# A prefetch hint on the closing branch of the loops of all five engines

## The chip, the cores and the metric

The kernel runs on one core of one Trainium2 chip. The core has five engines, each with an instruction stream of its own: TensorE (PE, its weight loads as PEld), VectorE (DVE), ScalarE (ACT), GpSimd (POOL) and SyncE (SP, which only issues transfers here). They wait for each other through semaphores. The metric is the device time of one execution in microseconds (us).

## The reference

One layer of a network on u, 2 x 2048 rows of 512 numbers. The rows are normalized, and then two branches run on the same normalized rows and are added to u:

```
xn = layernorm(u)
# branch 1: a state-space block
z, x, B, C, dt = split(xn @ in_proj_w)           # 512 -> 1024, 1024, 64, 64, 16
x  = silu(causal_conv1d(x, conv_weight, conv_bias))
B, C = elu(B) + 1, elu(C) + 1
a  = exp(-softplus(dt + dt_bias) * exp(A_log))
y  = ssd_chunked(C, B, x, a) + D * x              # 16 heads, a state carried along the sequence
y  = rmsnorm(y) * norm_scale * silu(z)
attn = y @ out_proj_w
# branch 2: a gated feed-forward block of width 2048, with Walsh-Hadamard transforms
h  = fwht(xn * SU_ug)
h  = silu(h @ W_gate.T * s_gate) * (h @ W_up.T * s_up)
ffn = fwht(h * SU_dp) @ W_down.T * s_down
out = u + attn + ffn
```

## The kernel before

A first part (0 to some 160 us) loads the weights, folds the transforms and scales into them and splits each into two 16-bit halves, a high and a low one. From then on every product is three matmuls (high x high, high x low, low x high).

The second part runs over 16 blocks of 256 rows. Each engine has its list of steps for a block, written out by hand as strings (`PE_STEPS`, `DVE_STEPS` and so on), and a Python function `body(i)` that emits the block's instructions in that order. What is emitted stands in a loop of the chip, whose counter sets the values that the semaphore waits compare with. Nothing else orders the engines: each runs its own list as fast as its waits let it.

- TensorE: one loop of 8 passes, two blocks in each pass (`body(j * 2)` and `body(j * 2 + 1)`), closed by a branch at line 1010. The steps of a block begin with `bc` (24 matmuls of 144 columns), `xp0` and `xp1` (24 of 256 columns each), `F0` (48 of them, two groups), the transposes `qk`, the sums `cs` and `F1`, and end with `O0`, `D13`, `D14`, `st11`, `D15` and `O1`, whose 24 matmuls of 512 columns are the output products. `F0` to `F15` are the feed-forward block's first products, `D0` to `D15` its second.
- VectorE: block 0 written out, then a loop of 7 passes (line 1358), then a loop of 8 (line 1361), one block in each pass.
- ScalarE (line 1151) and GpSimd (line 1158): loops of 16 passes.
- SyncE: block 0 written out, then a loop of 14 passes (line 883), then the last block.

Where one block goes over into the next, TensorE's first wait is the one of `bc` for `xT_loaded`: the normalized rows of the new block, which SyncE has moved by four transposing transfers (`turn_x`, lines 265 and 266) after VectorE and ScalarE have made them. In every second block TensorE's loop closes there, in between `O1` and the next `bc`. In the others the same steps follow each other within the pass, without a branch.

Of the kernel before, what the change touches and what calls it, by code (L numbers as in the profile page):

```python
# [24 lines left out]
NBLK = SEQ // TB  # L25
NBLOCKS = BATCH * NBLK
# [82 lines left out]
def kind(step):  # L109
    return step.rstrip("0123456789")  # L110


def index(step):
    return [int(c) for c in step[len(kind(step)):]]
# [8 lines left out]
def filled(step):  # L123

    return RING.index(step) + 1


def emptied(step):

    return READ[RING_READER[kind(step)]].index(step) + 1  # L130
# [10 lines left out]
def program(nc, u, in_w, conv_w, conv_b, a_log, dt_bias, d_param, norm_scale, out_w,  # L141
# [10 lines left out]
    with ctx:  # L152
# [108 lines left out]
        def turn_x(sp, i):  # L261
            for j in range(NT):
                sp.wait_ge(x_split, (i + 1) * NT + j + 1)
                sp.sem_inc(turns, 1)
                sp.dma_start(xnT[:, :, 0, j * P:(j + 1) * P], x_hi[:, j, :], transpose=True).then_inc(xT_loaded, 16)
                sp.dma_start(xnT[:, :, 1, j * P:(j + 1) * P], x_lo[j], transpose=True).then_inc(xT_loaded, 16)
# [520 lines left out]
        def by_tile(ap):  # L787

            return ap.rearrange("p (a d) -> p a d", d=P)
# [34 lines left out]
        def bcast(ap, n):  # L824
            return ap.unsqueeze(len(ap.shape)).to_broadcast(list(ap.shape) + [n])

        @block.sync
        def _(sp):
            sp.wait_ge(prepared, 5)

            def body(i, following, first=False):
                for s in SP_STEPS:
                    k, at = kind(s), index(s)
                    if k == "store":
                        if not first:
                            sp.wait_ge(out_ready, i * NT)
                            sp.dma_start(out_v[i - 1], res[:, :, :]).then_inc(out_stored, 16)
                    elif k == "bw":
                        sp.wait_ge(act_emptied, (i + 1) * NR_ACT + emptied("cs"))
                        sp.dma_start(cs_dram.rearrange("c h t -> h c t"), csT[:, :, :]).then_inc(cs_stored, 16)  # L840
                    elif k == "bd":
                        c, q = at
                        if c == 0 and q == 0:
                            sp.wait_ge(cs_stored, (i + 1) * 16)
                        if c == 0 and q == 2:
                            sp.wait_ge(out_stored, (i + 1) * 16)
                        if c == 1 and q < 2:
                            sp.wait_ge(ring_filled, (i + 1) * NR + filled(f"itr0{q}"))
                        sp.dma_start(M[q][:, :, :], cs_dram[c, 4 * q:4 * q + 4, :].unsqueeze(0).to_broadcast([P, 4, P])).then_inc(cs_spread[q], 16)
                    elif k == "xin":  # L850
                        sp.wait_ge(v_turned[2], (i + 1) * 2 * 16)
                        sp.sem_inc(turns, 1)
                        sp.wait_ge(v_turned[3], (i + 1) * 2 * 16)
                        sp.dma_start(xin[:, :, :], x_v[following]).then_inc(x_loaded, 16)
                    elif k == "res":
                        sp.wait_ge(ring_filled, (i + 1) * NR + filled("itr11"))
                        sp.dma_start(res[:, :, :], x_v[i]).then_inc(res_loaded, 16)
                    elif k == "td":
                        n = at[0]
                        if n == 0 and not first:  # L860
                            for c in range(NT):
                                sp.wait_ge(yT_loaded[c], i * 4 * 16)
                                sp.sem_inc(turns, 1)
                        sp.wait_ge(v_split, i * 4 + n + 1)
                        sp.sem_inc(turns, 1)
                        for u, src in enumerate((v_hi[n % 2], v_lo[n % 2])):
                            sp.dma_start(v16[:, 2 * n:2 * n + 2, :, u, :].rearrange("p c t d -> p (c t) d"), src, transpose=True).then_inc(v_turned[n], 16)
                    elif k == "yd":
                        c, hf = at
                        sp.wait_ge(y_split, i * 4 + 2 * c + hf + 1)  # L870
                        sp.sem_inc(turns, 1)
                        for u, src in enumerate((y_hi[c][hf], y_lo[c][hf])):
                            sp.dma_start(yT[c][:, 4 * hf:4 * hf + 4, u, :], src, transpose=True).then_inc(yT_loaded[c], 16)  # L873
                    elif k == "xd":
                        sp.wait_ge(ug_filled, (i + 2) * KF)
                        sp.sem_inc(turns, 1)
                        sp.wait_ge(ring_filled, (i + 1) * NR + max(filled("xp3"), filled("z11")))
                        sp.sem_inc(turns, 1)
                        turn_x(sp, i)

            sp.sem_inc(out_stored, 16)
            body(0, 1, first=True)
            with sp.Fori(0, NBLOCKS - 2) as f:
                body(f + 1, f + 2)
            body(NBLOCKS - 1, 0)
            sp.wait_ge(out_ready, NBLOCKS * NT)
            sp.dma_start(out_v[NBLOCKS - 1], res[:, :, :]).then_inc(out_stored, 16)
            sp.wait_ge(x_loaded, 16 * (NBLOCKS + 1))
            sp.wait_ge(out_stored, 16 * (NBLOCKS + 1))
            sp.wait_ge(xT_loaded, 4 * 16 * (NBLOCKS + 1))  # L890

        @block.tensor
        def _(pe):
# [113 lines left out]
                                 first=False, last=not down_closes(c)).then_inc(acc_filled, 1)  # L1007

            pe.sem_inc(ring_filled, NR)
            with pe.Fori(0, NBLOCKS // 2) as j:  # L1010
                body(j * 2)
                body(j * 2 + 1)

        @block.scalar
        def _(act):
# [132 lines left out]
                        act.wait_ge(dve_emptied, (i + 1) * NR_DVE + emptied("itr11"))  # L1148
                        high_xn(act, i, at[0])

            with act.Fori(0, NBLOCKS) as j:
                body(j)

        @block.gpsimd
        def _(pool):
            pool.sem_inc(vd_ready, 4)
            pool.wait_ge(prepared, 5)
            with pool.Fori(0, NBLOCKS) as i:
                for s in POOL_STEPS:
                    k, at = kind(s), index(s)  # L1160
                    if k == "vw":
                        c, hf = at
                        pool.wait_ge(act_emptied, (i + 1) * NR_ACT + emptied("cs"))
                        if c == 0 and hf == 0:
                            for q in range(4):
                                pool.wait_ge(v_turned[q], (i + 1) * 2 * 16)

                        n = 2 * c + hf
                        pool.wait_ge(vw_ready, (i + 1) * 4 + n)
                        if n == 0:  # L1170
                            pool.wait_ge(dve_emptied, i * NR_DVE + emptied("int11"))
                        else:
                            pool.wait_ge(dve_emptied, (i + 1) * NR_DVE + emptied(f"int{(n - 1) // 2}{(n - 1) % 2}"))
                        pool.tensor_tensor(by_tile(vd[:, :]), v16[:, 4 * hf:4 * hf + 4, c, 0, :], v16[:, 4 * hf:4 * hf + 4, c, 1, :], ALU.add)  # L1174
                        pool.drain()
                        vh = vd[:, :].rearrange("p (h d) -> p h d", d=HD)
                        pool.tensor_tensor(vw32[:, :].rearrange("p (h d) -> p h d", d=HD), vh,
                                           bcast(dec3[:, 1, c, 8 * hf:8 * hf + 8], HD), ALU.mult)
                        pool.tensor_tensor(vh, vh, bcast(row3[:, 2, 8 * hf:8 * hf + 8], HD), ALU.mult).then_inc(vd_ready, 1)
                    elif k == "sd":  # L1180
                        c, hf = at
                        n = 2 * c + hf
                        pool.wait_ge(act_emptied, (i + 1) * NR_ACT + emptied("cs"))
                        pool.wait_ge(state_ready, (i + 1) * 4 + n - 1)
                        half = state[:, hf * 512:(hf + 1) * 512].rearrange("p (h d) -> p h d", d=HD)
                        pool.tensor_tensor(half, half, bcast(dec3[:, 2, c, 8 * hf:8 * hf + 8], HD), ALU.mult).then_inc(state_faded, 1)  # L1186

        @block.vector
        def _(dve):
# [165 lines left out]
            nc.vector.memset(q_low[:, :, :], 0.0)  # L1355
            start_sequence()
            body(0, first=True)
            with dve.Fori(0, NBLK - 1) as j:
                body(j + 1)
            start_sequence()  # L1360
            with dve.Fori(0, NBLK) as j:
                body(j + NBLK)
            final_sum(NBLOCKS)

# [23 lines left out]
```

## Time and profile before

| | |
|---|---|
| runs before | median 1885.15 us of 3 (1884.44 to 1885.6) |
| span of the profiled execution, first to last instruction | 1883.3 us |
| TensorE busy | 1808.6 us, 96% |
| VectorE busy | 1387.9 us, 74% |
| ScalarE busy | 1228.6 us, 65% |
| GpSimd busy | 308.9 us, 16% |
| mean granted TensorE clock | 0.991 |

The profiler records one execution. It gives the span from the first to the last instruction; the time of a run holds a little more around it. An engine's busy time counts its compute instructions; register instructions, branches and semaphore instructions are listed with their line, but not counted. [...] The engines' code is loaded by transfers as well: the DMA queues of the kind "instruction" are these.

### The profile page before, as it was taken

The page shows a single profiled execution, that of the slowest core. Times are in us where ns is not written, and L with a number is a line of the kernel's source. Part 1 is how long each engine was busy: PE and PEld are TensorE (multiplying, and loading weights), DVE is VectorE, ACT ScalarE, POOL GpSimd, SP SyncE. Part 2 cuts the span into 40 slices and gives each one's busy share as a digit, 9 for nine tenths or more (in the row PEclk, how much of TensorE's full clock was granted, in tenths as well). Part 3 has the DMA queues.
Part 4 walks back from the last instruction along what each step waited for, and adds up shares of the span by engine and source line. Part 5 has one row for each costly group of instructions (what it writes and reads, how often), then busy time and mean ns, then how long its engine had stood idle before and what let it go on. Part 6 is the DMA issues. An engine that isn't in the chain of part 4 may idle for free.

```text
span 1883.3 us, 40159 instructions
## 1 busy us (share of the span) xinstructions
PE 1808.6 (96%) x13745; PEld 1244.5 (66%) x13746; DVE 1387.9 (74%) x2859; ACT 1228.6 (65%) x2583; POOL 308.9 (16%) x270
## 2 busy tenths in 40 slices
PE   5779999999999999999999999999999999999998
PEld 2346767576776767576766768677675757666674
DVE  6986867768585877758585877858686786848686
ACT  7957848476665848566574848556583857658483
POOL 0000202112030202103030211203020211203020
PEclk9989999999999999999999999999999999999999
DMA  8212122221312222121312222121312312131222
GB/s 320 71 65 57 47 57 80 46 71 34 79 43 75 62 57 79 32 71 44 81 46 58 79 46 74 37 72 46 88 49 57 79 32 82 34 80 46 61 75 57
DMA packets 217544, 125.60 MB, mean 67 GB/s; under 512 B 179662, under 2 KB 180790, under 8 KB 216886
## 3 DMA queue, kind: packets, MB, share of 16 engines
q1 hardware_dynamic: 216870, 122.30, 24.0%
q8 instruction: 129, 2.11, 0.5%
q10 hardware_dynamic: 528, 1.05, 0.2%
q14 instruction: 17, 0.14, 0.0%
HBM read 72.18 MB, written 8.65 MB: 43 GB/s over the span
## 4 chain that ended last, share of the span: by engine, by line
PE 80%; DVE 10%; issue 3%; DVEq 2%; SPq 2%; ACT 1%; DMA 1%; ACTq 0%
PE bank L912 78%; SPq L873 1%; DVE pair L228 1%; DVE pair L230 1%; DVEq L1287 1%; DVE wi L666 1%; DVEq L1312 1%; DVE v L1289 1%; DVE Mx L1271 1%; DVE wug L624 1%; PE bank L728 0%; PE bank L732 0%; DMA wi<-n_L_attn_out_proj_w_dram 0%; PE bank L729 0%; DVE pair L223 0%
## 5 line engine op out<-in xcount | busy, mean ns | idle before, releaser
L912 PE MATMUL bank<-pair,wug 128*128 128x256 f16 x6144 | 699.8, 273 | 0.0
L912 PEld LDWEIGHTS bank<-pair,wug 128*128 128x128 f16 x6144 | 596.3, 98 | 90.3 <-issue 3.4
L912 PE MATMUL bank<-wd,h 128*128 128x512 f16 x1536 | 360.4, 379 | 1.8 <-DVE h L1244 1.6
L1186 POOL TENSOR_TENSOR state<-state,dec 128x512 f32<-128x512 f32 x64 | 80.0, 1260 | 1104.1 <-ACT neg L1101 830.7
L1233 DVE SCALAR_TENSOR_TENSOR pair<-pair,conv 128x256 f32<-128x256 f32 x384 | 180.1, 513 | 105.5 <-ACT pair L1049 94.8
L912 PEld LDWEIGHTS bank<-wd,h 128*128 128x128 f16 x1536 | 148.0, 98 | 165.4 <-DVE h L1244 5.1
L912 PE MATMUL bank<-wi,pair 128*128 128x512 f16 (+1 forms) x1152 | 200.3, 328 | 3.6 <-DVEq L1346 3.0
L912 PE MATMUL bank<-pair,wi 128*128 128x256 f16 x1536 | 183.8, 282 | 18.9 <-issue 18.9
L912 PEld LDWEIGHTS bank<-pair,wi 128*128 128x128 f16 x1536 | 154.7, 101 | 41.9 <-issue 20.1
L1115 ACT ACTIVATE Mx<-Mx,cs_own 128x128 f32<-128x128 f32 x512 | 162.2, 387 | 6.3 <-DMA Mx<-cs_rows 5.9
L912 PEld LDWEIGHTS bank<-wi,pair 128*128 128x128 f16 x1152 | 99.6, 98 | 100.0 <-DVEq L1346 3.8
L1174 POOL TENSOR_TENSOR pair<-v 128x512 f32<-128x512 f16 x64 | 86.7, 1354 | 426.3 <-DMA v<-pair 377.1
L1266 DVE TENSOR_TENSOR Mx<-Mx,Gm 128x512 f32<-128x512 f32 x128 | 111.6, 872 | 38.4 <-ACT Mx L1119 24.4
L1064 ACT ACTIVATE pair<-bank,gate_scale 128x256 f32<-128x256 f32 x128 | 60.4, 472 | 75.9 <-PE bank L912 54.8
L1093 ACT ACTIVATE stateK<-state 128x512 f16<-128x512 f32 x64 | 39.7, 620 | 82.5 <-DVE state L1298 82.5
L1064 ACT ACTIVATE tg<-bank,gate_scale 128x256 f32<-128x256 f32 x128 | 59.9, 468 | 50.8 <-PE bank L912 49.0
L1298 DVE SCALAR_TENSOR_TENSOR state<-bank,state 128x512 f32<-128x512 f32 x64 | 43.8, 684 | 63.8 <-PE bank L912 63.8
L1240 DVE SCALAR_TENSOR_TENSOR tg<-tg,h_scale,bank 128x256 f32<-128x256 f32 x128 | 60.8, 475 | 40.1 <-ACT tg L1064 34.2
L1271 DVE TENSOR_TENSOR Mx<-Mx 128x512 f16<-128x512 f32 x96 | 78.3, 815 | 10.8 <-ACT Mx L1130 9.1
L1119 ACT ACTIVATE Mx<-Mx 128x512 f32<-128x512 f32 x128 | 80.6, 630 | 8.1
L912 PE MATMUL bank<-wo,yT 128*128 128x512 f16 x384 | 85.5, 379 | 0.0
L912 PE MATMUL bank<-wo,Mx 128*128 128x512 f16 x384 | 85.5, 379 | 0.0
(253 smaller groups left out, 2716.0 us busy)
## 6 DMA issues: line engine op xcount, KB each, us to landing
Mx<-cs_rows SPq DMA_DIRECT2D x128, 256.0 KB, 3.6
pair<-in_L_attn_u_dram SPq DMA_DIRECT2D x17, 512.0 KB, 3.3
Mx<-in_L_attn_u_dram SPq DMA_DIRECT2D x16, 512.0 KB, 3.6
out_dram<-Mx SPq DMA_DIRECT2D x16, 512.0 KB, 2.8
big<-in_L_ffn_W_down_dram SPq DMA_DIRECT2D x2, 2048.0 KB, 16.8
wug<-in_L_attn_in_proj_w_dram SPq DMA_DIRECT2D x2, 2048.0 KB, 12.6
pair<-in_L_ffn_W_gate_dram SPq DMA_DIRECT2D x4, 1024.0 KB, 5.3
pair<-in_L_ffn_W_up_dram SPq DMA_DIRECT2D x3, 1024.0 KB, 15.5
```

Of the source, the lines that this page charges most:

```text
L912: ins = nc.tensor.matmul(out, lhsT, rhs, start=first and n == 0, stop=last and n == len(pairs) - 1)
L1064: nc.scalar.activation(tg[c % 2][:, :], ug[c % 2][:, 0:TB], ACT.Silu, scale=gate_scale[:, c:c + 1]).then_inc(gate_ready, 1)
L1093: nc.scalar.activation(stateK[:, hf * 512:(hf + 1) * 512], state[:, hf * 512:(hf + 1) * 512], ACT.Copy, scale=1.0 / LOW).then_inc(state_hi ...
L1115: nc.scalar.activation(M[q][:, n, :], M[q][:, n, :], ACT.Relu, scale=-1.0, bias=cs_own[:, c, 4 * q + n:4 * q + n + 1])
L1119: nc.scalar.activation(M[q][:, :, :], M[q][:, :, :], ACT.Exp, scale=-1.0).then_inc(M_exp, 1)
L1174: pool.tensor_tensor(by_tile(vd[:, :]), v16[:, 4 * hf:4 * hf + 4, c, 0, :], v16[:, 4 * hf:4 * hf + 4, c, 1, :], ALU.add)
L1186: pool.tensor_tensor(half, half, bcast(dec3[:, 2, c, 8 * hf:8 * hf + 8], HD), ALU.mult).then_inc(state_faded, 1)
L1233: ins = nc.vector.scalar_tensor_tensor(cv[n % 2][:, c, :], x[:, c, j:j + TB], conv[:, CX * j + t:CX * j + t + 1], cv[n % 2][:, c, :], ALU. ...
L1240: nc.vector.scalar_tensor_tensor(tg[c % 2][:, :], tg[c % 2][:, :], h_scale[:, c:c + 1], ug[c % 2][:, TB:2 * TB], ALU.mult, ALU.mult).then_ ...
L1266: nc.vector.tensor_tensor(M[q][:, :, :], M[q][:, :, :], Gm[:, c, :].unsqueeze(1).to_broadcast([P, 4, P]), ALU.mult).then_inc(M_whole, 1)
L1271: nc.vector.tensor_tensor(M_lo[q], M[q][:, :, :], M_hi[q], ALU.subtract).then_inc(M_ready, 1)
L1298: nc.vector.scalar_tensor_tensor(half, o[:, :], 1.0 / PEAK, half, ALU.mult, ALU.add).then_inc(dve_emptied, 1)
```

## The change

In all six loops the call that opens the loop gets `hint_back_edge=True` (and the engine is named in it, where it was the engine's own method before). The body of the loops and all else stay as they are.

```diff
-            with sp.Fori(0, NBLOCKS - 2) as f:
+            with nc.Fori(0, NBLOCKS - 2, engines=[mybir.EngineType.SP], hint_back_edge=True) as f:
                 body(f + 1, f + 2)
...
-            with pe.Fori(0, NBLOCKS // 2) as j:
+            with nc.Fori(0, NBLOCKS // 2, engines=[mybir.EngineType.PE], hint_back_edge=True) as j:
                 body(j * 2)
                 body(j * 2 + 1)
...
-            with act.Fori(0, NBLOCKS) as j:
+            with nc.Fori(0, NBLOCKS, engines=[mybir.EngineType.Activation], hint_back_edge=True) as j:
                 body(j)
...
-            with pool.Fori(0, NBLOCKS) as i:
+            with nc.Fori(0, NBLOCKS, engines=[mybir.EngineType.Pool], hint_back_edge=True) as i:
...
-            with dve.Fori(0, NBLK - 1) as j:
+            with nc.Fori(0, NBLK - 1, engines=[mybir.EngineType.DVE], hint_back_edge=True) as j:
                 body(j + 1)
...
-            with dve.Fori(0, NBLK) as j:
+            with nc.Fori(0, NBLK, engines=[mybir.EngineType.DVE], hint_back_edge=True) as j:
                 body(j + NBLK)
```

In the program this is one instruction for each loop, the first one of every pass. [...] On TensorE, where the loop begins (L892 ends the first part, L1010 is the line of the loop, L902 the first register instruction of `bc`):

```order
 L892 UNCONDITIONAL_BRANCH
 L1010 UNCONDITIONAL_BRANCH
+L1010 BRANCH_PREFETCH_HINT
 L1010 ISA
 L902 ISA
```

No other row of TensorE moves; the loop's body is one instruction longer. On VectorE, at the head of its first loop (L1307 is the last step of block 0, L1204 the first of a block; the second loop, L1361, has the same):

```order
 L1307 SCALAR_TENSOR_TENSOR stateK<-stateK,state 64x512 x2
 L1358 UNCONDITIONAL_BRANCH
+L1358 BRANCH_PREFETCH_HINT
 L1358 ISA
 L1204 TENSOR_SCALAR raw<-bank,scal 128x2x128
```

Here too the one instruction is all that is added; it stands ahead of VectorE's wait for `bc`. ScalarE, GpSimd and SyncE have one row more each, at the same place.

## Rows read from the trace of the kernel before

**Rows 1.** The page: busy time by engine, and the chain's shares by engine
```profile
PE 1808.6 (96%) x13745; PEld 1244.5 (66%) x13746; DVE 1387.9 (74%) x2859; ACT 1228.6 (65%) x2583; POOL 308.9 (16%) x270
...
PE 80%; DVE 10%; issue 3%; DVEq 2%; SPq 2%; ACT 1%; DMA 1%; ACTq 0%
```
**Rows 2.** TensorE's waits from 200 to 1870 us: us in total, times, longest
```profile
PE bank L912 <- issue: 18.9, 7, 2.9
PE bank L912 <- DVE h L1244: 1.6, 5, 0.4
PE bank L912 <- DMA pair<-pair: 0.5, 2, 0.3
```
**Rows 3.** Timeline of TensorE at its loop's second jump: start, us, matmuls
```profile
583.59 4.26 PE L912 MATMUL bank<-wo,Mx 128*128 128x512 f16 x19
587.69 1.67 PE L912 MATMUL bank<-wi,pair 128*128 128x144 f16 x24
589.20 0.27 PE L912 MATMUL bank<-pair,wi 128*128 128x256 f16 x1
592.22 0.37 PE L912 MATMUL bank<-pair,wi 128*128 128x256 f16 x1 [2.75 <-issue]
```
**Rows 4.** DMA queues from 589.9 to 592.2 us: packets, MB, share
```profile
q8 instruction: 1, 0.02, 2.6%
q1 hardware_dynamic: 1, 0.00, 0.1%
```
**Rows 5.** DMA queues from 344.5 to 1031 us, the only instruction queue there
```profile
q8 instruction: 52, 0.85, 0.5%
```
**Rows 6.** Line L1010, TensorE's loop: ns min/median/max; the branch of all passes, then the second
```profile
L1010 PEldq FUSED_REGOPS  x8: 78/78/83, 162.3 to 1661.8; - x8
...
L1010 PEldq COMPARE_BRANCH  x8: 83/3540/3869, 370.1 to 1873.0; - x8
...
L1010 PEldq COMPARE_BRANCH  x1: 3407/3407/3407, 583.9 to 583.9; - x1
```
**Rows 7.** Lines L1358 and L1151, the closing branches of VectorE and ScalarE
```profile
L1358 DVEq COMPARE_BRANCH  x7: 50/56/67, 369.2 to 1012.4; - x7
...
L1151 ACTq COMPARE_BRANCH  x16: 40/45/54, 262.9 to 1871.4; - x16
```
**Rows 8.** The chain at the first jump: start, us, what
```profile
370.73 3.39 DMA pair<-pair
374.12 0.12 issue
```
**Rows 9.** Windows from `bc` to F1 behind the seven jumps: length, PE busy; PEclk
```profile
374.24:388.41 14.17, 11.41 (x113) 10.16 (x113) 6.28 (x17) 5.62 (x14) 0.00 (x0) 1.00 0.23 76
...
1232.08:1248.04 15.96, 13.08 (x113) 11.04 (x113) 6.28 (x17) 5.63 (x14) 0.00 (x0) 0.89 0.20 68
...
sum 108.59, PE 89.68 PEld 76.14 DVE 43.94 ACT 39.37 POOL 0.00; mean PE 12.81 PEld 10.88 DVE 6.28 ACT 5.62 POOL 0.00
```
**Rows 10.** The same windows: seven in mid-pass (their sum), and the first pass
```profile
sum 78.75, PE 78.75 PEld 71.16 DVE 43.94 ACT 38.19 POOL 0.00; mean PE 11.25 PEld 10.17 DVE 6.28 ACT 5.46 POOL 0.00
...
163.48:174.74 11.26, 11.26 (x112) 10.17 (x113) 6.55 (x19) 5.75 (x15) 0.00 (x0) 1.00 0.01 1
```
**Rows 11.** Waits of VectorE and ScalarE at the head of a block, all blocks
```profile
ACT neg L1054 <- DVE neg L1211: 103.0, 16, 7.0
...
DVE raw L1204 <- PE bank L912: 86.8, 15, 6.2
```
**Rows 12.** DMA queues from 137.1 to 164 us, all there are
```profile
q1 hardware_dynamic: 2448, 1.05, 15.9%
```
**Rows 13.** Windows of whole blocks: seven behind a jump (sum), seven others (slowest, sum)
```profile
sum 764.67, PE 745.76 PEld 521.63 DVE 547.49 ACT 483.37 POOL 133.95; mean PE 106.54 PEld 74.52 DVE 78.21 ACT 69.05 POOL 19.14
...
268.39:374.24 105.85, 105.24 (x836) 73.75 (x834) 78.16 (x162) 69.04 (x147) 19.13 (x16) 1.00 0.22 56
...
sum 738.40, PE 736.30 PEld 516.03 DVE 550.15 ACT 482.68 POOL 134.10; mean PE 105.19 PEld 73.72 DVE 78.59 ACT 68.95 POOL 19.16
```

## Prediction

> **What bounds the kernel now.** I read the page's busy table and chain first: TensorE is busy 96% of the span and carries 80% of the chain, so time is won only where TensorE stands still or runs slow [rows 1]. Its waits in the stretch of the loops then leave one entry of size: 18.9 us in 7 waits "for issue", that is, for nothing that the profile's semaphores show; all its waits for other engines and transfers together make 2.1 us [rows 2]. Seven is the number of times that TensorE's loop of 8 passes jumps back. The timeline of the second jump shows where they sit: the last output product of a pass ends, the 24 matmuls of `bc` run, one matmul of `xp0` runs, and then TensorE stands for 2.75 us in front of a matmul of the same step, whose operands the one before it already had [rows 3].
>
> Next I looked for what came in that gap. Between 589.9 and 592.2 us, almost the whole gap, the DMA engines moved two packets, and one of them, with nearly all the bytes, is an instruction packet of 0.02 MB [rows 4]. So the gap is a wait for code. The queue of these packets (q8) moves 52 of them between 344.5 and 1031 us, 16 for each pass of TensorE's loop (some 214 us), and no other instruction queue appears in that stretch [rows 5]. So only one engine's code keeps being loaded, and the branches say whose: TensorE's closing branch takes 3540 ns in the median and 83 when it falls through, while those of VectorE and ScalarE take 40 to 67 ns, and GpSimd's and SyncE's read like them [rows 6, 7]. Their loops stay in their instruction memories; TensorE's does not.
>
> The cost of one jump has two parts, then. The branch itself (3407 ns from 583.9 at the second jump) mostly costs nothing: from there TensorE still has 3.8 us of output products in hand, up to the first `bc` matmul at 587.69, and that matmul follows without a gap [rows 3, 6]. At the first jump `bc` starts 0.12 us after the last transpose of x has landed, so there too the branch is not what it waited for [rows 8]. The part that shows is the second load, of the code behind the first fifty instructions of the loop. It ends in 2.75 us of standing still, and then the clock: from `bc` to the matmuls of F1 a pass with a jump ahead of it needs up to 15.96 us at a granted clock of 0.89 (14.17 at the first jump, where it stayed at 1.00) [rows 9]; the same steps in the middle of a pass, where they stand a second time and follow without a jump, need 11.25 us (78.75 in seven), all of it busy [rows 10].
>
> **The change, part by part.** It adds one instruction at the head of each pass of six loops and moves nothing else.
>
> The hints on VectorE, ScalarE, GpSimd and SyncE: nothing to win, since the branches are at 40 to 67 ns [rows 7]. Their price: the trace has no hint; the nearest row is the register instruction at the same place, 78 ns [rows 6], so I take 0.08 us and bound it by 0 and by twice that. It is covered at the head of a block, where VectorE waits some 5.8 us for `bc` (86.8 us in 15 waits) and ScalarE 6.4 us for VectorE (103.0 in 16) [rows 11]; GpSimd waits for ScalarE there and SyncE for the final sum. Without this cover 0.16 us in 15 blocks would be 2.4 us.
>
> TensorE's hint: 8 times 0.08 us, covered by the products in hand. What it may give:
>
> 1. The branch. If the loop's first code line is there when the branch comes, 3.4 to 3.9 us of branch become about 0.1 (the 83 ns of the branch that falls through). What that gives TensorE is bounded by its idle time in front of `bc`, which the waits put at 0.5 us in all [rows 2]; behind it the transposes of x decide. I take 0, bound 0.5.
>
> [...]
>
> The sum of step 2: from `bc` to F1 the seven passes behind a jump take 108.59 us, the seven middles 78.75 [rows 9, 10]. The difference is 29.84 us: 18.9 of standing still and 10.9 of slower matmuls (89.68 busy against 78.75). That is the upper bound. Part is given back, since the other engines use the gap to catch up: whole blocks from `bc` to `bc` are 764.67 us in the seven behind a jump and 738.40 in the seven others, a difference of 26.27 [rows 13]. The 3.6 us between the two are what a block without a gap loses later. I take 26.3, as a block without a gap is just what the blocks behind a jump should become. If all seven become like the slowest of the others (105.85), the gain is 764.67 - 740.95 = 23.7.
>
> The profiled execution has a span of 1883.3 us, the median of the runs is 1885.15; the 1.85 us around the span don't change. 1885.15 - 26.3 = 1858.8 us. The likeliest case's own range is 1855 (gap wholly kept, 29.8 and 0.5) to 1864 (23.7 less 0.4 of a rest of the gap at each jump, 2.8).
>
> **Rivals.** *Only the branch gets faster.* If the second line is asked for when the sequencer reaches the end of the first, the gap stays: the sequencer can't pass `bc`'s wait for the transposes before they land, and from there everything is as today. For it: the gap today starts just there. Against it: the first pass, and that a pass loads 16 packets with no other gap [rows 2, 5]. The gain is step 1's 0 to 0.5 us: 1884.9.
>
> *The hint does nothing.* No row shows that the chip acts on one given some 210 us ahead of its branch. By this 1885.2, with the hints covered. [...]
>
> *The gap shrinks by half.* If the chip first loads the line behind the loop's end and delays the second line, some 1.4 us of gap stay at each jump, and with them part of the clock's loss: half of 26.3 is 13, so 1872.
>
> *The small loops lose their lines.* A hint on VectorE could reload the target's line in place of one that the loop still needs, where today none is loaded. VectorE's branch takes its loops back 13 times; a load inside the block of the size of TensorE's (2.75 us) could reach TensorE each time through `h`, 13 times 2.75 = 36 us against 26 won: 1895. It decides from 10 of the 13 loads on. Against it: the branches at 56 ns and no such packet in 686 us [rows 5, 7].
>
> **How the numbers follow.** Likeliest case 0.64, half a gap 0.07, only the branch 0.13, nothing 0.10, small loops 0.06. The predicted time is the likeliest's, 1858.8. The first two hold 0.71, which is under 8 in 10, so the range reaches on to the unchanged cases: 1854 to 1886. What a measurement of this kernel can tell from no change is about 0.2%, 3.8 us. Faster takes the first two: 0.71; same the next two: 0.23; slower 0.06.
>
> **What would show it.** In the profile after, TensorE's closing branch at about 0.1 us in place of 3.5 shows step 1. Step 2: no waits for issue in the loops, the steps from `bc` to F1 at 11.25 us behind a jump too, a granted clock of 1.00 there, and 16 or fewer packets on q8 per pass. Blocks of 105.2 to 105.9 us throughout show the sum. A branch at 0.1 us with the 2.75 us still there means that the second line is asked for late, and step 2 is wrong; a branch still at 3.5 us means that the hint isn't acted on. Packets on a second instruction queue in every block, or branches of VectorE over 1 us, would be the slower rival. New waits of `bc` for the transposes above 0.5 us a block would mean that I gave too little back.

## The result, and the profile after

The kernel with the hints takes 1855.31 us in the median (1854.23 to 1857.24, 4 runs), the one before 1884.8 on the same chip (1884.0 to 1885.6, 4 runs): a ratio of 0.9848 with a 95% interval from 0.9834 to 0.9862, 29.5 us less. Forecast were 1858.8 us, 26.3 less.

First the page of the kernel after: busy time and the chain by engine.

```profile
PE 1798.7 (97%) x13745; PEld 1240.1 (67%) x13746; DVE 1388.6 (75%) x2859; ACT 1226.0 (66%) x2583; POOL 307.3 (17%) x270
...
PE 74%; DVE 13%; DVEq 4%; issue 3%; SPq 2%; DMA 1%; ACT 1%; ACTq 0%
```

TensorE's busy time fell by 9.9 us against [rows 1]. It runs as many matmuls as before, so this is the granted clock (PEclk in the profile, 1.00 at its highest), 0.996 in the mean where it was 0.991: the same steps have 89.68 us of busy time in the seven windows behind a jump, six of them at 0.89, and 78.75 in mid-pass [rows 9, 10]. Now all of TensorE's waits from 200 to 1860 us:

```profile
PE bank L912 <- DVE h L1244: 2.3, 7, 0.5
PE bank L912 <- DMA pair<-pair: 1.2, 3, 0.8
```

The entry "issue" of 18.9 us in [rows 2] is gone. Next, line L1010, TensorE's loop (ns min/median/max):

```profile
L1010 PEldq BRANCH_PREFETCH_HINT  x8: 36/36/45, 160.5 to 1634.3; - x8
...
L1010 PEldq COMPARE_BRANCH  x8: 88/357/389, 370.0 to 1844.4; - x8
```

The hint costs 0.04 us a pass, and the closing branch takes 357 ns where it took 3540 [rows 6]. The timeline of TensorE at the second jump, to be held against [rows 3]:

```profile
579.78 4.70 PE L912 MATMUL bank<-wo,Mx 128*128 128x512 f16 x21
584.68 1.67 PE L912 MATMUL bank<-wi,pair 128*128 128x144 f16 x24 [0.21 <-DMA pair<-pair]
586.19 5.40 PE L912 MATMUL bank<-pair,wi 128*128 128x256 f16 x48
```

Where TensorE stood for 2.75 us behind the first matmul of `xp0`, the 48 of `xp0` and `xp1` now follow `bc` in one piece. What is left is 0.21 us in front of `bc`, for a transposed part of x. The windows from `bc` to F1 behind the seven jumps (length, busy times by engine, then the granted clock), first, second and sum:

```profile
374.00:385.26 11.26, 11.26 (x113) 10.17 (x113) 6.29 (x17) 5.46 (x14) 0.00 (x0) 1.00 0.25 95
584.68:595.93 11.25, 11.25 (x112) 10.17 (x113) 6.29 (x17) 5.45 (x14) 0.00 (x0) 1.00 0.27 95
...
sum 78.76, PE 78.76 PEld 71.21 DVE 43.98 ACT 38.16 POOL 0.00; mean PE 11.25 PEld 10.17 DVE 6.28 ACT 5.45 POOL 0.00
```

108.59 us [rows 9] have become 78.76, what the middles of the passes took [rows 10], at a granted clock of 1.00. Now whole blocks from `bc` to `bc`: the sum of the seven behind a jump; the slowest of the seven that end at one, and their sum; then the first block and its start:

```profile
sum 734.54, PE 734.54 PEld 516.73 DVE 547.73 ACT 481.81 POOL 133.86; mean PE 104.93 PEld 73.82 DVE 78.25 ACT 68.83 POOL 19.12
...
689.61:795.74 106.13, 105.24 (x836) 73.75 (x834) 78.43 (x162) 68.86 (x147) 19.13 (x16) 1.00 0.25 57
...
sum 739.96, PE 736.54 PEld 516.03 DVE 550.80 ACT 481.57 POOL 132.33; mean PE 105.22 PEld 73.72 DVE 78.69 ACT 68.80 POOL 18.90
...
161.67:174.59 12.92, 12.92 (x113) 11.23 (x113) 6.55 (x19) 6.06 (x15) 0.00 (x0) 0.87 0.00 1
161.67:268.24 106.57, 106.57 (x835) 74.96 (x836) 78.07 (x164) 69.28 (x148) 19.16 (x16) 0.98 0.22 56
```

The span fell from 1883.3 to 1854.6 us, by 28.7. Against [rows 13], the blocks behind a jump give 30.13 (764.67 - 734.54), and those that end at a jump take 1.56 more (739.96 - 738.40). The first block begins 1.81 us earlier and is 1.66 longer than before (163.48 to 268.39, [rows 10, 13]), since in this execution a stretch of lower clock (0.87) fell into its start; both lie ahead of the first jump, and neither is shown to be the hints' doing. 30.13 - 1.56 + 1.81 - 1.66 = 28.7.

Last, the code. The instruction packets around the second jump, after: 575.0 to 580.5 us (up to the branch), 581.6 to 583.1 (behind it), and one whole pass from 374.1 to 584.6.

```profile
q8 instruction: 1, 0.02, 1.2%
...
q8 instruction: 1, 0.02, 5.4%
...
q8 instruction: 15, 0.25, 0.5%
```

And the kernel before around its second jump: up to the branch (578.4 to 583.9), during the branch (to 587.4), from its end to 589.9, and from there to 591.1.

```profile
q8 instruction: 1, 0.02, 1.2%
...
q8 instruction: 1, 0.02, 1.9%
...
q1 hardware_dynamic: 271, 0.52, 58.1%
...
q8 instruction: 1, 0.02, 5.0%
```

Before, three packets: one ahead of the branch (I read it as the line behind the loop's end), one during the branch (as the target), and one 2.5 us after the branch has ended (as the line that TensorE then stands for). After, two: one ahead of the branch and one right behind it, and a pass has 15 in place of 16. So I read that the hint, given some 210 us earlier, acts late in the pass: the target's line is loaded in the place of the line behind the loop's end. The trace doesn't say what a packet holds, and the counts alone would also fit a target's line that is kept from the pass before. The last pass speaks against that: there the branch falls through, and in four of the six kernels of this document that have TensorE's hint one more packet of q8 comes behind it (in the one with all three changes, below, at 1841.3 us, 1.1 us after the branch began), and in none of the five that have the loop without it: as if the line behind the loop's end had yet to be loaded there.

Between the branch's end and the third packet, the kernel before moved 0.52 MB of data and no code. That is the reload of u, 512 KB, which SyncE issues as its last step of a block (`res`, line 857). I had not looked at it ahead of the prediction, and it became the question of the experiments.

### The profile page after: what moved, and what is told of

Read it like the earlier page. It is cut to its first block, busy times and chain, and to the rows that moved or that the text cites. A ratio compares the mean times of both kernels' runs of the same rounds, so it can differ in the third digit from the quotient of the medians.

```text
span 1854.6 us, 40228 instructions
## 1 busy us (share of the span) xinstructions
PE 1798.7 (97%) x13745; PEld 1240.1 (67%) x13746; DVE 1388.6 (75%) x2859; ACT 1226.0 (66%) x2583; POOL 307.3 (17%) x270
## 4 chain that ended last, share of the span: by engine, by line
PE 74%; DVE 13%; DVEq 4%; issue 3%; SPq 2%; DMA 1%; ACT 1%; ACTq 0%
PE bank L912 72%; SPq L873 1%; DVE pair L228 1%; DVE pair L230 1%; DVE Mx L1271 1%; DVEq L1312 1%; DVEq L1287 1%; DVE v L1289 1%; DMA big<-in_L_ffn_W_down_dram 1%; DVE wug L624 1%; DVE h L1244 1%; DVE wi L666 1%; DVE vw L1302 1%; DMA pair<-pair 1%; DVE pair L1280 1%
## 5 line engine op out<-in xcount | busy, mean ns | idle before, releaser
L912 PE MATMUL bank<-pair,wi 128*128 128x256 f16 x1536 | 174.2, 274 | 0.0
L912 PEld LDWEIGHTS bank<-pair,wi 128*128 128x128 f16 x1536 | 150.4, 98 | 17.6
```

What stands on the lines that cost most here:

```text
L912: ins = nc.tensor.matmul(out, lhsT, rhs, start=first and n == 0, stop=last and n == len(pairs) - 1)
```

## The experiments

The expectations are in the times of the first comparison, where the kernel before took 1884.8 us. Each kernel is timed against the one before on its chip, which took 1880.3 to 1882.9 us in the median there, with more spread (1867.7 to 1887.7) than in the first comparison. So I read the times themselves beside the ratios, and call two kernels different from 0.2% on.

**Whose hint.** The hint on TensorE's loop alone (line 1010), and on the five other loops alone.

> The hint stands in TensorE's loop alone. Theory (the whole gain is the wait for code behind TensorE's jumps): as with all five hints, 1855 us (1853 to 1857), with no wait for issue in the loops. Rival (the other loops' hints give part of the gain, or cost some of it): away from 1855 by more than 2 us, to either side.

> The hint stands in the loops of the other four engines alone. Theory: nothing to win and the price is covered, 1884.8 us (1883 to 1887), seven waits for issue of 2.5 to 2.9 us as before. Rival (their hints make them load code that they had): over 1887 us, with instruction packets in every block on the queue of 8 KB packets.

TensorE's alone: 1857.33 us, ratio 0.9878 [0.9862, 0.9894]. The others alone: 1879.66 us, ratio 0.9997 [0.9977, 1.0017]. TensorE's waits in the first and the second:

```profile
PE bank L912 <- DVE h L1244: 2.8, 7, 0.6
PE bank L912 <- DMA pair<-pair: 1.3, 4, 0.4
```
```profile
PE bank L912 <- issue: 16.6, 7, 2.9
PE bank L912 <- DMA pair<-pair: 1.8, 5, 0.8
```

The first time lies 2.3 us above the 1855 that I had expected, just outside the 2 us that I had allowed, and its ratio is 0.3% higher than with all hints, since the kernel before was faster on this chip. So the times alone leave room for a small share of the other hints. The other two readings show none: TensorE's hint alone takes every stop for issue away, and the others alone neither win nor cost anything that can be told. The gain is TensorE's.

**Is it the branch, or the cover?** The cover is what TensorE has in hand of the first line while the second one comes. No hint, but the loop's head placed at slot 0 of a code line, the stretch of the program that one code packet brings. A line is 256 instructions: in the kernel without a loop, below, the trace has 26871 instructions of TensorE (13292 matmuls, 13292 weight loads, 287 semaphore instructions) over 105 packets of q8, from the start of the one at 163.7 us to that of the last at 1839.1, 255.9 each. In the kernel before, the stop stands behind the 25th matmul and its weight load [rows 3], some fifty instructions behind the loop's head. With the head at slot 0 the branch should be as slow as before, but bring 256 instructions.

```diff
-            with pe.Fori(0, NBLOCKS // 2) as j:
+            with nc.Fori(0, NBLOCKS // 2, engines=[mybir.EngineType.PE], head_slot={mybir.EngineType.PE: 0}) as j:
```

> No hint; the head of TensorE's loop is put at the start of a code line, so that 256 of the loop's instructions stand in the first line in place of the 54 of before. Theory (the next line is asked for as a line is entered, and 54 instructions are too few to cover its 4.9 us): the branch still takes 3.4 to 3.9 us under the products in hand, but 256 instructions last some 12 us, so the gap is gone without a hint: 1855 us (1853 to 1858). Rival 1 (the branch's own 3.5 us is what the hint saved): 1885, as before. Rival 2 (a line is asked for only when the sequencer reaches its end): the gap of 2.7 us stays, moved to the first line's end, 1885.

1852.98 us, ratio 0.9857 [0.984, 0.9873]. The branch line, and all that TensorE waits for:

```profile
L1010 PEldq COMPARE_BRANCH  x9: 83/3792/4075, 160.4 to 1841.7; - x9
```
```profile
PE bank L912 <- DMA pair<-pair: 1.6, 5, 0.4
PE bank L912 <- DVE h L1244: 0.2, 1, 0.2
```

The branches are as slow as ever, and the whole gain is there. So the 3.5 us of the branch cost nothing that shows (step 1), and the stops come from the second line alone. Its packet, in the windows 580.9 to 585.2 and 585.2 to 586.4 us of the second jump (`bc` starts at 583.86):

```profile
q1 hardware_dynamic: 661, 0.62, 64.7%
...
q8 instruction: 1, 0.02, 4.9%
```

It comes at 585.2 us, while the first line's 256 instructions (each matmul and its weight load are two) last until F1, some 11 us behind `bc`. So the second line is asked for long before the first one's end: the rival "only the branch gets faster" falls by this, too.

**Less cover.** The same with the head at slot 226, so that 30 instructions come in.

> No hint; the head is put 30 instructions ahead of a line's end, 24 fewer than before. Theory (asked for on entry): the second line is there at the same time after the branch, but TensorE reaches the end of the first some 12 matmuls of bc (0.75 us) sooner, so the gap grows from 2.7 to about 3.4 us and the time by 7 times 0.75: 1890 us (1888 to 1893). Rival (asked for when the sequencer reaches the line's end): it is asked for a little sooner, the gap stays at 2.7 us or less, and the time is 1883 to 1885.

1880.77 us, ratio 1.0003 [0.9991, 1.0016]: no slower than before, and my forecast for it missed. What came is what the rival had forecast, a stop no longer than before; but the head at slot 0 has already excluded it. TensorE's waits, and its timeline at the second jump:

```profile
PE bank L912 <- issue: 18.2, 7, 3.0
...
586.95 1.05 PE L912 MATMUL bank<-wi,pair 128*128 128x144 f16 x14 [0.35 <-DMA pair<-pair]
590.75 1.38 PE L912 MATMUL bank<-wi,pair 128*128 128x144 f16 x10 [2.76 <-issue]
```

The stop moved forward, into `bc` (14 matmuls and their weight loads are the 28 instructions there), as it must with 30 instructions; but it didn't become longer. The queues at this jump, from 583.7 to 586.7, to 588.3 and to 589.4 us:

```profile
q1 hardware_dynamic: 545, 0.19, 66.6%
...
q1 hardware_dynamic: 235, 0.45, 80.5%
...
q8 instruction: 1, 0.02, 5.4%
```

The code packet again starts just when the data of the reload ends, but 1.7 us after the end of the branch in place of 2.5, because SyncE issued the reload earlier (1.3 us after the branch began, before 2.8). What the smaller cover loses, the earlier packet gives back. SyncE was earlier since two of its transposes ahead of the reload were issued faster here, one of y in 1.27 us (before 1.97) and the last of x in 1.26 (before 2.07). That gave me a new reading of the 2.5 us between branch and packet: the line is asked for at once, but its packet queues behind the reload's 512 KB.

**The reload out of the way.** No hint; SyncE issues `res` three steps earlier, so that its data is through by the time of the jump.

```diff
-store bw bd00 bd01 bd02 bd03 td0 td1 td2 td3 xin bd10 bd11 bd12 bd13 yd00 yd01 yd10 yd11 xd res
+store bw bd00 bd01 bd02 bd03 td0 td1 td2 td3 xin bd10 bd11 bd12 bd13 yd00 yd01 res yd10 yd11 xd
```

> No hint; SyncE's reload of the 512 KB of u (res) stands ahead of the last transposes of y in place of behind those of x. Theory (the second code line is asked for as the first is entered, but its packet waits in the DMA engines for the reload, whose packets end just where it starts): it starts 1.0 to 1.5 us after the branch in place of 2.5, the gap shrinks from 2.7 to about 1.4 us, and the time by 7 times 1.3 us or, if the clock then stays up, 7 times 2.9: 1864 to 1876 us. Rival (the 2.5 us are the sequencer's own): gaps of 2.5 to 2.9 us as before, 1884 us.

1863.24 us, ratio 0.9914 [0.9899, 0.9929]. TensorE's waits:

```profile
PE bank L912 <- issue: 7.3, 7, 1.3
```

From `bc` to F1 behind the first two jumps:

```profile
373.84:385.85 12.01, 11.41 (x112) 10.17 (x113) 6.28 (x17) 5.62 (x14) 0.00 (x0) 1.00 0.12 45
585.00:597.66 12.66, 11.41 (x114) 10.16 (x113) 6.28 (x17) 5.63 (x14) 0.00 (x0) 1.00 0.12 44
```

At the second jump the branch ends at 584.6 us; nothing at all moves until 585.3, and then comes the code packet (window 585.3 to 586.7):

```profile
q8 instruction: 1, 0.02, 5.4%
```

0.8 us from the branch's end to the packet, where it was 2.5 (at all seven jumps 0.77 to 0.83 and 2.45 to 2.63): the 1.7 between them were the queue behind the reload. I had expected the packet at 1.0 to 1.5 us, and the time lies just under my range. The branch is as slow as before (3.7 us in the median). The stops shrink from 18.9 to 7.3 us in all, and the granted clock reads 1.00 behind all seven, the longest 1.3 us, where it read 0.89 behind six of the seven of 2.5 to 2.9 [rows 9]. So 11.6 of the 18.9 us of stops were the reload's.

**Both.** All hints and the early reload.

> All five hints, and the reload of u ahead of the last transposes of y. Theory: with the hints no gap is left for it to shorten, so 1855 us (1853 to 1857). Rival (the hint kernel still loses time to the reload): under 1853.

1853.17 us, ratio 0.9854 [0.9839, 0.9869]: 0.1% under the kernel with the hints, no difference that can be told. In the kernel with the hints the packet goes out ahead of the reload anyway: at the second jump at 581.7 us, where SyncE issues the reload at 583.7.

**No loop at all.** TensorE's 16 blocks written out, no hints.

```diff
-            with pe.Fori(0, NBLOCKS // 2) as j:
-                body(j * 2)
-                body(j * 2 + 1)
+            for i in range(NBLOCKS):
+                body(i)
```

> TensorE's loop is written out: 16 blocks in a row, no branch, no hint. Theory (the hints take away all that a jump costs): as with the hints, 1855 us, at most 2.4 us less (the late starts of bc, if the packets at the jump cause them), 1852 to 1856. Rival (a jump has a cost that the hint leaves): under 1851.

1856.78 us, ratio 0.9879 [0.9864, 0.9894]; I had expected it a little lower, at most 1856. The hint leaves nothing of the jump's price that this can show: code without any jump isn't faster. It has code packets too, though (109 on q8), and in it TensorE still waits 2.8 us for h, which VectorE makes; more on that below.

**Where the rest is.** What remains in the kernel with the hints are the waits for h (2.3 us) and the late x in front of `bc` at the jumps (1.2). All hints and the head at slot 0: the packet ahead of the branch then comes some 11 us before it in place of 5.4.

> All five hints, and the head of TensorE's loop at the start of a code line. If hint and place remove the same wait, they don't add up: as with either alone, 1853 to 1856 us. The place also moves the packet that is loaded as the last line of the pass is entered from 5.4 to some 11 us ahead of the branch, away from the transposes of y; if those packets are what makes some transposes take 2 us in place of 1.2, the late start of bc (2.4 us over the seven jumps with the hints) shrinks by half: 1852 to 1854. Rival (what is left of the late start has nothing to do with packets): 1855.

1851.92 us, ratio 0.9849 [0.9835, 0.9862]. First SyncE in the kernel with the hints, around the second jump (its packets lie at about 575.1 and 581.7 us), and line 266, every second transpose of x, in ns min/median/max:

```profile
573.35 1.20 SPq L873 DMA_TRANSPOSE Mx<-Gm  x1
574.59 1.95 SPq L873 DMA_TRANSPOSE Mx<-neg  x1
...
580.95 2.44 SPq L266 DMA_TRANSPOSE pair<-pair  x1
...
L266 SPq DMA_TRANSPOSE pair<-pair x34: 1249/1262/2443, 154.4 to 1844.9; - x34
```

The first packet meets a transpose of y, which takes 1.95 us to issue; SyncE is late by that, and so the second packet meets the last transpose of x, 2.44 us. Now the same places in this kernel, at its third jump (packets at about 778.8 and 791.3 us), then TensorE's only wait in the loops, and the sum of its seven blocks that end at a jump:

```profile
784.26 1.27 SPq L873 DMA_TRANSPOSE Mx<-neg  x1
...
789.94 1.27 SPq L266 DMA_TRANSPOSE pair<-pair  x1
791.48 1.17 SPq L857 DMA_DIRECT2D Mx<-in_L_attn_u_dram  x1
...
L266 SPq DMA_TRANSPOSE pair<-pair x34: 1249/1262/1324, 155.0 to 1839.9; - x34
...
PE bank L912 <- DMA pair<-pair: 0.2, 1, 0.2
...
sum 735.34, PE 734.93 PEld 516.17 DVE 548.89 ACT 481.62 POOL 133.86; mean PE 104.99 PEld 73.74 DVE 78.41 ACT 68.80 POOL 19.12
```

The first packet finds no transpose in its way, x is through when the second comes, and that one only delays the issue of the reload. (It is one of the four jumps where x is in time; at the other three `bc` still starts 0.3 us late.) The blocks take 735.34 us in place of 739.96: 4.6 us, as much as lies between the spans (1854.6 and 1850.1). The medians lie only 0.18% apart, so this rests on the traces.

The late x is the smaller part of it. Held step by step against a block behind a jump (104.93 us), the seven blocks that end at a jump lose 3.1 us with the hints alone in front of `D12`, some 89 us into the block, and 2.4 at the next `bc`; with the head at slot 0 too, nothing and 0.9. `D12` waits for h. The wait in the second block with the hints; then every second transpose of v there, and with the head at slot 0 too:

```profile
357.59 1.25 PE L912 MATMUL bank<-wd,h 128*128 128x512 f16 x5 [0.48 <-DVE h L1244]
...
L867 SPq DMA_TRANSPOSE v<-vw x64: 1188/1194/2267, 182.5 to 1779.2; - x64
...
L867 SPq DMA_TRANSPOSE v<-vw x64: 1188/1191/1235, 183.1 to 1774.8; - x64
```

With the hints alone, each of these seven blocks has a transpose of v that a code packet slows (1.43 to 2.27 us), 33 us into it; with the head at slot 0 too, none has. Over all twelve traces, of the 168 blocks between the first and the last, 43 have one, and each of them loses 0.22 to 0.89 us at `D12`; of the other 125, 115 lose at most 0.13. No run moves that transpose alone, so this link is read from the traces and not tested. Nor is a slow transpose all of the late x: with the head at slot 0 and no hint none of line 266 takes over 1.37 us, and `bc` still waits 1.6 us for x.

**All three together**, and **hints with the least cover** (head at slot 226).

> All hints, the head of TensorE's loop at the start of a code line, and the early reload of u in one kernel. Theory (the second line is asked for on entry and its packet waits behind the reload's; either of the three alone already takes the stop away, and what is left over is the late start of x behind a code packet): nothing is left to add up, so 1849 to 1854, within 0.2% of the kernel with hints and the head at the start (1851.9). Rival (each of the three takes away a share of its own): 1840 to 1847.

> All hints, and the head of TensorE's loop 226 instructions behind a line's start, so that the hint brings in only 30 instructions behind the jump. Theory (the second line is asked for on entry; its packet now has only the 30 instructions as cover, but the branch lands at once, so that the packet is asked for some 3 us earlier against the reload): if it still ends up behind the reload, gaps of 1 to 3 us stay at each jump and the time is 1860 to 1875; if it gets ahead of it, its packet starts 1.1 to 1.3 us behind the branch, as with the hint alone, gaps are under 1.5 us and the time is 1854 to 1860. Rival (a hint keeps both lines in, so that the head's place doesn't matter): 1852 to 1857 and no gap at all.

All three: 1851.61 us, ratio 0.9834 [0.9819, 0.9849]. It is the fastest by its median, but within 0.1% of hints and head at slot 0, and of the head alone: there is nothing to add up. Hints with 30 instructions of cover: 1853.1 us, ratio 0.9838 [0.9821, 0.9854]; its timeline at the second jump:

```profile
583.90 1.67 PE L912 MATMUL bank<-wi,pair 128*128 128x144 f16 x24
585.41 5.40 PE L912 MATMUL bank<-pair,wi 128*128 128x256 f16 x48
```

and its code packet, from 581.0 to 582.4 us:

```profile
q8 instruction: 1, 0.02, 5.5%
```

No stop. The time and the missing stop are what the rival had forecast, that a hint keeps both lines. The packet decides against it: the second line is still loaded behind the jump, but right behind it, at about 581.1 us: some 2.8 us before `bc` begins, and ahead of the bulk of the reload. The same 30 instructions without a hint cost 18.2 us of stops.

## Why the prediction was right

**Step 1, the branch: right.** It takes 0.36 us in place of 3.5 (I had said about 0.1), and this gives TensorE nothing: with the head at slot 0 it takes 3.8 us and the time is as good.

**Step 2, the load behind it: right in its mechanism, with a part that I hadn't seen.** The second line is asked for within some 0.8 us of the branch's end, as the first is entered; a first line that is there in time moves this forward; the gap and the slow clock go (108.59 to 78.76 us, the upper bound of 29.84 in full). But I took 4.9 us from entry to use for a fixed duration. In truth 1.7 us of it are a queue behind the reload of u, and so the margin is more than the 0.4 us that I gave: at the second jump the packet is through by 583.1 us, 3 us ahead of the first matmul of `xp0` (586.19). The rival "half a gap" falls: no gap is left, and the line behind the loop's end isn't loaded ahead of the second one, but, as the packets read, not at all.

**The term that was mis-sized: the give-back.** The step was: "I take 26.3, as a block without a gap is just what the blocks behind a jump should become." They became faster than that: 104.93 us each, against 105.49 in the mean of the others before [rows 13] (738.40 / 7), and the others aren't at the 105.2 to 105.9 that I forecast throughout, but at 105.43 to 106.13. What I compared with wasn't a block without a jump, but one that ends at a jump, and the seven of these lost 3.9 us before: 2.5 in front of `D12`, in a wait for h, and 1.4 at a late x. So the 3.6 us between the two bounds were no give-back. Nothing is given back behind a jump. The blocks that end at one lose 1.56 us more than before (3.1 at `D12`, 2.4 at x). 30.13 - 1.56 = 28.57 in place of 26.3: the whole error of the term. That the loss at `D12` goes with where the code packets fall is shown by the two kernels with hints and the head moved, to slot 0 (735.34 us) or 226: neither has any of it. What makes x late at the jumps stays open in part. Why these blocks lose more with the hints than before isn't tested: a slowed transpose of v stands in all seven with the hints and in four before (1.41 to 1.57 us there), and the other engines no longer have a 2.8 us stop in which to get ahead.

**The hints on the other engines: right**, at 0.04 us each and no effect. No loop lost its lines (the rival "small loops"): the other instruction queue, q14, moved 17 packets in the whole execution, as before, and VectorE's closing branch takes 61 ns in the median.

**"The hint does nothing": wrong.** One given some 210 us ahead is acted on: the branch takes 0.36 us where it took 3.5, and, as the packets read, its target's line is loaded some 5.4 us ahead of it. The line after the target is still loaded behind the jump (at 581.7 us, 0.8 us after the branch's end).

Open stays what makes up the time from a code packet's start to the first matmul of its line, 2.3 us in the kernel before (589.9 to 592.22) and 2.6 with the early reload (585.4 to 588.0); no run here takes that apart.

## What to carry to other kernels

In this kernel the closing branch of a long loop cost time where the code behind the first line came late (stops of 18.9 us in all), not in the branch itself (3.8 us with the head at slot 0, and no stop for issue). In others, look for a stop "for issue" some dozens of instructions behind the loop's head, with a code packet in it, and for what the DMA engines move just ahead of that packet. A hint on the branch or a loop head at the start of a code line removed it here, and moving a large transfer out of the way took 11.6 of its 18.9 us. One of the first two was enough (1855.31 us and 1852.98), the head's place costs no instruction in the loop, and they didn't add up (1851.92 with both). Look, too, at what else the code packets meet: a loop moved by some slots met other transfers here. When you estimate what a stall gives back, compare with a stretch that doesn't itself end in the same event.

## What the runs showed of the hardware

- At TensorE's jumps the second line's packet waits behind data: 0.77 to 0.83 us from the branch's end to the packet with the reload out of the way, 2.45 to 2.63 behind its 512 KB.
- SyncE's transposing transfers are issued more slowly while a code packet moves: one of x took up to 2.44 us, where 1.26 is the median. From 200 us on, 20 transposes before and 22 after take over 1.4 us, and each of them has a code packet within it; not each one that meets a packet is slow (10 and 7 are not).
- A hint given some 210 us ahead is acted on, as the packets read, only some 5.4 us ahead of its branch, and one packet per pass is saved (15, not 16). With the hint TensorE's branch takes 0.36 us in the median where it is taken, and 0.09 where it isn't; without, 3.5 and 0.08.
- Behind stops of 0.6 to 1.3 us (the early reload) the granted clock read 1.00 from `bc` to F1 at all seven jumps; with those of 2.5 to 2.9 us it was 0.89 at six of seven, but 1.00 at the first one [rows 9].
